# Row 0's chain between the edge blocks and the node loop: own buffers, sources of the additions, transposes, fused row steps

**Profiler page.** One profiled execution on the slowest core, in us unless ns is written; L12 is line 12 of the kernel. 1 busy time (PEld: TensorE's weight loads), 2 busy tenths in 40 slices (PEclk: granted clock), 3 DMA queues, 4 the chain that ended last, 5 costly groups with the idle time before them and its releaser, 6 DMA issues.

```text
span 1206.3 us, 18925 instructions
## 1 busy us (share of the span) xinstructions
PE 1138.5 (94%) x5347; PEld 911.1 (76%) x5347; DVE 820.4 (68%) x1646; ACT 849.1 (70%) x1373; POOL 622.4 (52%) x740
## 2 busy tenths in 40 slices
PE   1989999999999999998689999999999999999997
PEld 1768888888888888876435688888888888888885
DVE  3775767767576675466547577777777777677757
ACT  3577767777686766755347688878787887878772
POOL 6452351424424151212102377878777787878776
PEclk9989999999999999998678999999999999999999
DMA  7789542414234141274230545656665565656424
GB/s 199 221 301 367 136 93 53 94 36 90 58 70 97 32 96 27 28 176 65 37 76 18 152 109 158 179 151 178 167 167 143 143 182 154 182 167 173 126 76 143
DMA packets 86283, 154.42 MB, mean 128 GB/s; under 512 B 45592, under 2 KB 48862, under 8 KB 78605
## 3 DMA queue, kind: packets, MB, share of 16 engines
q1 hardware_dynamic: 51676, 122.96, 36.7%
q0 software_dynamic: 34560, 30.90, 12.8%
HBM read 100.68 MB, written 52.97 MB: 127 GB/s over the span
## 4 chain that ended last, share of the span: by engine, by line
PE 88%; DVE 5%; ACT 3%; issue 2%; DMA 1%; POOL 1%; DVEq 0%; SPq 0%; ACTq 0%; POOLq 0%
PE bank L1858 34%; PE bank L2172 18%; PE bank L1900 18%; PE bank L1862 6%; PE bank L2168 3%; PE bank L2233 1%; PE bank L2123 1%; PE bank L1910 1%; PE bank L2114 1%; DMA rows<-in_x_dram,src_cur 1%; PE bank L1955 1%; PE bank L2016 1%; PE bank L1956 1%; PE bank L2104 1%; DVE Pex L1681 1%
## 5 line engine op out<-in xcount | busy, mean ns | idle before, releaser
L745 POOL DMA_INDIRECT message_sums<-zsum,sum_row_i x36 | 74.3, 2064 | 213.1 <-DMA message_sums<-zsum,sum_row_i 142.3
L1858 PE MATMUL bank<-W4h,uTh 128*125 128x512 f32 x320 | 132.6, 414 | 0.0
L2172 PE MATMUL bank<-xTh,W3ah 128*128 128x500 f32 x320 | 131.8, 412 | 0.0
L867 POOL TENSOR_TENSOR xnb<-xraw,b_bc 125x512 f32<-125x512 f32 x80 | 103.6, 1295 | 48.8 <-DVE Pex L1681 48.8
L1858 PE MATMUL bank<-W4h,uTl 128*125 128x512 f32 x320 | 126.9, 396 | 0.0
L1858 PE MATMUL bank<-W4l,uTh 128*125 128x512 f32 x320 | 126.7, 396 | 0.0
L2172 PE MATMUL bank<-xTh,W3al 128*128 128x500 f32 x320 | 126.2, 394 | 0.0
L2172 PE MATMUL bank<-xTl,W3ah 128*128 128x500 f32 x320 | 125.5, 392 | 0.0
L1900 PE MATMUL bank<-fTh,W1h 128*128 128x500 f32 x324 | 125.5, 387 | 0.0
L1187 ACT ACTIVATE mish<-bank 128x500 f32<-128x500 f32 x80 | 47.0, 588 | 99.2 <-PE bank L2172 99.1
L1900 PE MATMUL bank<-fTh,W1l 128*128 128x500 f32 x288 | 112.2, 389 | 0.0
(11 more groups left out here) (320 smaller groups left out, 3288.1 us busy)
## 6 DMA issues: line engine op xcount, KB each, us to landing
message_sums<-b_bc SPq DMA_DIRECT2D x20, 1024.0 KB, 12.6
xraw<-in_x_dram SPq DMA_DIRECT2D x40, 448.0 KB
agg<-message_sums SPq DMA_DIRECT2D x20, 896.0 KB
ob<-in_x_dram SPq DMA_DIRECT2D x20, 896.0 KB
out_dram<-ob SPq DMA_DIRECT2D x19, 896.0 KB
steps_in<-sums_by_time SPq DMA_DIRECT2D x60, 62.5 KB
attr<-in_edge_attr_dram SPq DMA_DIRECT2D x20, 125.0 KB
drow_i<-in_dst_dram SPq DMA_DIRECT2D x10, 244.1 KB
```

Of the source, the lines that this page charges most:

```text
L745: nc.gpsimd.indirect_dma_start(message_sums[:, :], bass.IndirectOffsetOnAxis(ap=(sum_row_last if last else sum_row_i)[:, q:q + 1], axis=0) ...
L867: nc.gpsimd.tensor_tensor(xnb[:, c, w, :], xraw[:, c, w, :], b4_bc[:, :], ALU.add).then_inc(s["xnb_done"], 1)
L1858: op = nc.tensor.matmul(to, l, r, start=(m == 0), stop=(m == len(passes) - 1))
L2172: op = nc.tensor.matmul(banks[m][:, 0:R], l, r, start=False, stop=(n == len(passes) - 1))
```

**Timings so far.**

| what | before |
|---|---|
| time, median of 3 runs (lowest to highest) | 1208.97 us (1205.86 to 1212.9) |
| time and span of the profiled execution | 1208.13 us, 1206.3 us |
| busy TensorE, VectorE, ScalarE, GpSimd | 1138.5, 820.4, 849.1, 622.4 us |
| chain that ended last, TensorE's share | 88% |
| 480 to 559 us: TensorE busy, granted clock | 77.03 us, 1.00 |
| 559 to 577 us: TensorE busy, granted clock | 14.79 us, 0.72 |
| 577 to 618 us: TensorE busy, granted clock | 26.13 us, 0.58 |
| 618 to 660 us: TensorE busy, granted clock | 38.33 us, 0.93 |
| 660 to 760 us: TensorE busy, granted clock | 97.52 us, 0.99 |

**Reference program.**

```python
x = x + gnn(layernorm(x), (src, dst), edge_attr)     # 10000 x 512, 5000 edges
x = x + ffn(layernorm(x))                            # an ODE over the rows

def gnn(x, edge_index, edge_attr):
    src, dst = edge_index
    h = mish(concat([x[src], x[dst], edge_attr]) @ W1 + b1)
    messages = mish(h @ W2 + b2)
    agg = segment_sum(messages, dst, num_segments=x.shape[0])
    u = mish(concat([x, agg]) @ W3 + b3)
    y = x + u @ W4 + b4
    return (y - mean(y)) * rsqrt(var(y) + 1e-5) * gamma + beta

def ffn(x):                      # starts from row 0 alone: y0 = x[0]
    f = lambda z: tanh(tanh(z @ fW1.T + fb1) @ fW2.T + fb2) @ fW3.T + fb3
    # 9999 RK4 steps of dt = 1/9999 from y0; row t of the result is y after t steps
```

**Change tried.** The last edge block gets own high and low halves for tiles 2 and 3 (`zh_last`, `zl_last`). Row 125 is added from the bank and not from ScalarE's copy of it, and that copy comes behind the addition. TensorE does one product part of row 0 (`row_part`) ahead of the combines, one after the second and two after the last. Rows 96 to 125 of `b3_bc` and `y0` are turned by transposes instead of matmuls with one column. The three row steps of the normalisation become two `scalar_tensor_tensor`. The three low parts are spread over three iterations, and the wide product stands behind the second product of an iteration.

```diff
         last_sums.close()
+        last_halves = region("last_halves", 8192)
+        sb = sb_in(last_halves)
+        zh_last = sb("zh_last", [P, 2, D], f32r)
+        zl_last = sb("zl_last", [P, 2, D], f32r)
+        last_halves.close()
         row_early = region("row_early", 104448)
...
         TURNED = (4, 5, 6, 7)
+
+        def z_halves(q, at):
+
+            return (zh[:, q % 2, :], zl[:, q % 2, :]) if at is None or q < 2 else (zh_last[:, q - 2, :], zl_last[:, q - 2, :])
+
         SUM_LAG = 3
...
                 act.wait_ge(s["z_up"], S * i + q + 1)
-                if not (first and q < 2):
+                if not (first and q < 2) and (at is None or q < 2):
...
                 bank = banks[4 + q % 2 if at is None else at]
-                nc.scalar.activation(zh[:, q % 2, :], bank[0:P, :], ACT.Copy).then_inc(s["z_hi"], 1)
+                nc.scalar.activation(z_halves(q, at)[0], bank[0:P, :], ACT.Copy).then_inc(s["z_hi"], 1)
...
                     act.wait_ge(s["scattered"], 16 * (S * (i - 1) + q + 1))
+                if at is not None:
+                    act.wait_ge(s["row0_sum"], S * i + q + 1)
                 bank = banks[4 + q % 2 if at is None else at]
...
-            z_high(NE - 1, 0, at=LAST[0])
-            z_high(NE - 1, 1, at=LAST[1])
-            for q in range(2, S):
+            for q in range(S):
                 z_high(NE - 1, q, at=LAST[q])
-                sums_out(NE - 1, q - 2, at=LAST[q - 2])
-            for q in range(S - 2, S):
+            for q in range(S):
                 sums_out(NE - 1, q, at=LAST[q])
...
-            def row0_add(i, q, first=False, of=zsum):
+            def row0_add(i, q, first=False, at=None):
...
                     dve.wait_ge(s["table_filled"], 16 * FILLS)
-                dve.wait_ge(s["c_out"], S * i + q + 1)
+                dve.wait_ge(s["c_out" if at is None else "c_up"], S * i + q + 1)
                 if not first:
                     wait_apart(dve, s["row0_sum"], S * i + q)
-                nc.vector.tensor_tensor(b3_bc[96:P + 1, :], b3_bc[96:P + 1, :], of[96:P + 1, q, :], ALU.add).then_inc(s["row0_sum"], 1)
+                of = zsum[96:P + 1, q, :] if at is None else banks[at][96:P + 1, :]
+                nc.vector.tensor_tensor(b3_bc[96:P + 1, :], b3_bc[96:P + 1, :], of, ALU.add).then_inc(s["row0_sum"], 1)
...
                 bank = banks[4 + q % 2 if at is None else at]
-                nc.vector.tensor_tensor(zl[:, q % 2, :], bank[0:P, :], zh[:, q % 2, :].bitcast(f32),
-                                        ALU.subtract).then_inc(s["z_lo"], 1)
+                high, low = z_halves(q, at)
+                nc.vector.tensor_tensor(low, bank[0:P, :], high.bitcast(f32), ALU.subtract).then_inc(s["z_lo"], 1)
...
             nc.vector.tensor_tensor(sum_row_last[:, :], sum_row[:, :], dcol_f[:, :], ALU.add).then_inc(s["sumrow_made"], 1)
-            z_low(NE - 1, 0, LAST[0])
-            z_low(NE - 1, 1, LAST[1])
-            for q in range(2, S):
+            for q in range(S):
                 z_low(NE - 1, q, LAST[q])
-                row0_add(NE - 1, q - 2, of=zsum_last)
-            for q in range(S - 2, S):
-                row0_add(NE - 1, q, of=zsum_last)
+            for q in range(S):
+                row0_add(NE - 1, q, at=LAST[q])
             row_wait(8)
...
             row_wait(10)
-            nc.vector.tensor_tensor(row_cols[:, 2, :], banks[2][:, 0:KD], row_cols[:, 1, :], ALU.add).then_inc(s["row_steps"], 1)
+            row_sum = banks[2][:, 0:KD * 32].rearrange("p (k c) -> p k c", k=KD)[:, :, P - 96]
+            nc.vector.tensor_tensor(row_cols[:, 2, :], row_sum, row_cols[:, 1, :], ALU.add).then_inc(s["row_steps"], 1)
             row_wait(12)
...
             nc.vector.bn_aggr(row_mv[:, 1, :], row_st[:, 1, :]).then_inc(s["row_steps"], 1)
+            row_wait(21)
+            nc.vector.scalar_tensor_tensor(row_y[:, :], row_y[:, :], row_mv[:, 1, 0:1], gamma_bc[0:1, :],
+                                           ALU.subtract, ALU.mult).then_inc(s["row_sides"], 1)
+            dve.wait_ge(s["row_sides"], 4)
             row_wait(23)
-            nc.vector.tensor_scalar(row_y[:, :], row_y[:, :], row_mv[:, 1, 0:1], row_s[:, 1, 1:2],
-                                    ALU.subtract, ALU.mult).then_inc(s["row_steps"], 1)
-            row_wait(24)
-            nc.vector.tensor_tensor(row_y[:, :], row_y[:, :], gamma_bc[0:1, :], ALU.mult).then_inc(s["row_steps"], 1)
-            row_wait(25)
-            nc.vector.tensor_tensor(y0_x1[:, :], row_y[:, :], row_x_beta[:, :], ALU.add).then_inc(s["y0_stat"], 1)
+            nc.vector.scalar_tensor_tensor(y0_x1[:, :], row_y[:, :], row_s[:, 1, 1:2], row_x_beta[:, :],
+                                           ALU.mult, ALU.add).then_inc(s["y0_stat"], 1)
             dve.wait_ge(s["y0_stat"], 1)
...
-            def parts_low():
-                dve.wait_ge(s["rhs_hi"], 2)
-                nc.vector.tensor_tensor(steps_rhs[2 * H:3 * H, :], steps_in[2 * H:3 * H, :],
-                                        steps_rhs[2 * H:3 * H, :].bitcast(f32), ALU.subtract).then_inc(s["rhs_lo"], 1)
-                nc.vector.tensor_tensor(b3_parts(2).bitcast(f32r), b3_parts(0), b3_parts(1), ALU.subtract).then_inc(s["rhs_lo"], 1)
-                dve.wait_ge(s["rhs_hi"], 3)
-                nc.vector.tensor_tensor(b3_parts(4).bitcast(f32r), y0_beta[:, :], b3_parts(3), ALU.subtract).then_inc(s["rhs_lo"], 1)
+            def part_low(n):
+                dve.wait_ge(s["rhs_hi"], max(n, 1) + 1)
+                if n == 0:
+                    nc.vector.tensor_tensor(steps_rhs[2 * H:3 * H, :], steps_in[2 * H:3 * H, :],
+                                            steps_rhs[2 * H:3 * H, :].bitcast(f32), ALU.subtract).then_inc(s["rhs_lo"], 1)
+                if n == 1:
+                    nc.vector.tensor_tensor(b3_parts(2).bitcast(f32r), b3_parts(0), b3_parts(1), ALU.subtract).then_inc(s["rhs_lo"], 1)
+                if n == 2:
+                    nc.vector.tensor_tensor(b3_parts(4).bitcast(f32r), y0_beta[:, :], b3_parts(3), ALU.subtract).then_inc(s["rhs_lo"], 1)
...
                 x_low(0, it, it + 1, TURNED[it])
-                if it == 0:
-                    parts_low()
+                if it < 3:
+                    part_low(it)
                 if it == S - 1:
...
                 bank = banks[4 + q % 2 if at is None else at][0:P + 1, :]
-                nc.tensor.matmul(bank, same[:, q, :], zh[:, q % 2, :], start=True, stop=False)
-                nc.tensor.matmul(bank, same[:, q, :], zl[:, q % 2, :], start=False, stop=True).then_inc(s["c_up"], 1)
+                high, low = z_halves(q, at)
+                nc.tensor.matmul(bank, same[:, q, :], high, start=True, stop=False)
+                nc.tensor.matmul(bank, same[:, q, :], low, start=False, stop=True).then_inc(s["c_up"], 1)
...
             row_part(0)
-            row_part(1)
             for q in range(S):
...
                 if q == 1:
-                    row_part(2)
+                    row_part(1)
+            row_part(2)
             row_part(3)
...
             pe.wait_ge(s["row0_sum"], S * NE)
-            to_columns(b3_bc[96:P + 1, :], ident[96:P + 1, P:P + 1], 2, (s["row_steps"], 9))
+            pe.wait_ge(s["row_steps"], 9)
+            for k in range(KD):
+                op = nc.tensor.transpose(banks[2][:, k * 32:k * 32 + P + 1 - 96], b3_bc[96:P + 1, k * 128:(k + 1) * 128],
+                                         ident[96:P + 1, 96:P + 1])
+            op.then_inc(s["row_steps"], 1)
             pe.wait_ge(s["row_steps"], 17)
...
             for k in range(KD):
-                op = nc.tensor.matmul(banks[2][:, k:k + 1], y0[:, k * 128:(k + 1) * 128], one_col[0:1, :], start=True, stop=True)
+                op = nc.tensor.transpose(banks[2][:, k:k + 1], y0[:, k * 128:(k + 1) * 128], ident[0:1, 0:1])
             op.then_inc(s["y0T_up"], 1)
...
                 nc.tensor.matmul(banks[0][0:H, 0:NQ], V[0:KV, :], rule[:, :], start=True, stop=True).then_inc(s["q_a"], 1)
+                wait_apart(pe, s["q_g"], it + 1)
+                nc.tensor.matmul(banks[1][0:H, 0:G * NQ].rearrange("h (g c) -> h g c", g=G), fW2[0:H, 0:H],
+                                 gq[:, :].unsqueeze(1).to_broadcast([H, G, NQ]), start=True, stop=True).then_inc(s["q_w"], 1)
                 if isinstance(it, int):
...
                         op.then_inc(s["wide_up"], 1)
-                wait_apart(pe, s["q_g"], it + 1)
-                nc.tensor.matmul(banks[1][0:H, 0:G * NQ].rearrange("h (g c) -> h g c", g=G), fW2[0:H, 0:H],
-                                 gq[:, :].unsqueeze(1).to_broadcast([H, G, NQ]), start=True, stop=True).then_inc(s["q_w"], 1)
                 wait_apart(pe, s["q_h"], it + 1)
...
```

**After the run.** Faster: a run takes 0.69% less time than it did.

Over 14 executions of each, the changed kernel took 1199.99 us (1197.74 to 1205.79), the kernel before 1211.16 us (1203.71 to 1213.46). The ratio is 0.9931, with a 95% interval of 0.9912 to 0.995. By 1211.16 us that is 8.4 us (6.1 to 10.7) less; the two medians themselves are 11.2 us apart (a ratio of 0.9908) and the means 9.0 us, so the size of the gain is known to some 2 us at best. The forecast was 5.8 us less, and its range held the time, 0.5 us inside its lower end. The two spans of the profiled executions are 10.0 us apart (1206.3 and 1196.3 us).

The account below looks back on a forecast made before the run. Between TensorE-bound stretches, row 0's dependent chain binds from about 559 to 618 us. Gains of 2.0, 0.9 twice, 1.25, 0.65 and about 0.1 us sum to 5.8 us, giving 1203.2 us, range 1199.5 to 1207.5.

Parts of the forecast that it names:

- Where the chain binds: About 559 to 618 us: one dependent chain for row 0 binds; shortening it moves the whole node loop forward, nearly all kept.
- Own halves and additions from the bank: Before the turn of row 0's sums: lows done near 560.7, additions near 564.1, turn near 565.1 instead of 567.13; 2.0 us.
- the late product parts, not the additions, would bound the turn: Turn of row 0's sums: additions end near 564.1 us, TensorE's product parts bound until about 564.8 us.
- Turns by transposes: Turns of the sums and of y0 (583.81 us): four transposes replace eight matmuls of 1.83 us; 0.9 us gained at each.
- at the halved clock seen here four take about 0.95 us: At the turns: four transposes' time, scaled from sixteen that took 1.90 us at the fast clock.
- Row steps: Normalisation of row 0: one step hidden, two made one, leaving 0.70 us of 1.97 us; 1.25 us gained.
- one of three row steps hides behind GpSimd's power: Normalisation of row 0: one step runs beside GpSimd's power, part of the 1.25 us gain.
- Low parts dealt out and the wide product moved: Node loop iterations: one low part fits into each, 0.65 us gained; the moved wide product gives about 0.1 us.
- The way to the other side: TensorE's clock halves earlier under the product parts or rises later under the 6.1 us product: 1215 us; slower, chance 0.03.

**Why the prediction was right, and where it was not.**

**Main cause.** The kernel is faster because the chain of row 0, in which every engine waits for the one before it, got shorter by some 7 us, and the work behind it starts that much earlier: what comes behind takes 544.7 to 545.0 us in all eight traces. Cut into stretches, the two traces give 2.1 us for the additions of node 0's sums and the product parts beside them, 1.24 us for the turn of these sums from a row into columns, 0.60 us for the row steps of the normalisation, 2.32 us for the turn of y0 with the two products behind it, and 0.73 us for the iterations: 7.0 us, where 5.8 us were forecast. The timing, 8.4 us with an interval of 6.1 to 10.7 us, holds the 7.0 us. The 5.8 us lie just below it, though the median of 1199.99 us lay in the forecast range of 1199.5 to 1207.5 us. The total came near in part by luck: the turns and what follows them brought 1.8 us more than forecast, the row steps 0.65 us less. The time was 0.69% lower, and the forecast had held a gain of at most 0.5% for the likelier (0.57 against 0.40).

**Where the chain binds: right.** The forecast was that nothing in the node loop takes the gain back. It did not.

**Own halves and additions from the bank, 2.0 us: right.** 2.1 us between the two traces. With this part alone the kernel had a ratio of 0.9981 (2.3 us), though the interval (0.9954 to 1.0008) does not exclude none. The forecast that the late product parts, not the additions, would bound the turn held too: the additions ended at 562.90 us, the turn started at 563.86 us behind the parts.

**Turns by transposes, 0.9 us each: the direction right, the size too small.** The step that failed is "at the halved clock seen here four take about 0.95 us". At the halved clock (0.50 granted from 563.5 us) the turn of the sums took 0.60 us, and that gave 1.24 us. The estimate was scaled from transposes of 125 x 125 elements at the full clock; these are 30 x 30, and the traces show both kinds at both clocks: four of 125 x 125 took 0.59 us at the full clock and 1.07 us at the halved one (start of the node loop), four of 30 x 30 took 0.40 us (in the trace with the three row steps put back, where the clock was still full at this turn) and 0.60 us. So the smaller ones are cheaper, and the halved clock does not double them.

The second turn did not run at the halved clock at all: 0.41 us, and the products behind it ran at the full clock as well, 1.05 and 0.40 us where they had taken 1.86 and 0.59 us. The forecast held the clock for a property of the place. But the clock falls some time after TensorE's last burst, the turn of four tiles: here 2.2 us behind its end before the change, 5.1 and 5.3 us in the two traces after. From that end to the first V, the copy with which the iterations start, it was 8.2 us before and is 5.2 us now (fused steps 0.6, turn and products 2.3). The clock was full until these products were through in all three traces that have the transposes and the fused steps together; with the old steps and the new turn it fell under way, at 2.91 and 3.21 us from y0's turn to the first V; with the old turn and steps it was halved from the start, 4.72 us in both. A filler of ten unused matmuls ahead of y0 in the kernel before brought the same eight entries from 1.86 to 1.05 us, which shows the clock's price by itself. The clock fell even so, 1.6 us behind the start of y0's turn, and why is open: the length of the idle time alone does not decide it. The Trainium skill, "TensorE: Matmul & The Clock Gate", in the section "What's actually happening", calls the point at which the clock rises after a kernel's start "run-variable". In the eight traces here the fall varies in the same way.

**Row steps, 1.25 us: half of it.** The step that failed is "one of three row steps hides behind GpSimd's power", taken as free. The fused step ran on VectorE from 573.44 to 574.18 us, and GpSimd's first step on the variance, one element, started at 573.50 us and took 0.73 us instead of 0.18 us, until VectorE was done. That is 0.55 us of the missing 0.65 us; the rest is the last fused step, which took 0.74 us for the expected 0.70 us and started 0.12 us behind GpSimd's power where the old one had started 0.04 us behind it. With the three steps back the 0.18 us came back, and the chain was 0.60 us longer. The Trainium skill, "GPSIMD Engine Reference", section on specifications, has GpSimd's SBUF interfaces shared with VectorE, with contention when a VectorE instruction has two inputs in SBUF or runs in a two-port performance mode. The fused step has two inputs, the row and gamma, and the trace agrees: 0.73 us beside it, 0.18 us with VectorE idle. GpSimd's power, with VectorE idle beside it, kept its 0.58 us. Not every VectorE step does this, and not only those with two tensors: at the start of the node loop a one-column step of GpSimd took 1.28 us instead of 0.19 us beside a 128 x 2500 `tensor_scalar` with one tensor, in all eight traces, and kept its 0.26 us beside the statistics (`bn_stats`) of one tile.

**Low parts dealt out and the wide product moved, 0.75 us: right.** 0.73 us, and 20.12 to 20.19 us in the four traces that have them against 20.83 to 20.89 us in the four others, from the first V to the end of the iterations. The iteration that had held all three low parts went from 2.72 to 2.10 us, which is 0.62 us of it; the rest is spread over the other iterations.

**The way to the other side** was that the clock would fall earlier or rise later. In the changed kernel it fell 5.4 us behind the first product part instead of 6.2 us, and nothing was lost: the product parts were all but through, and the row product took 5.69 us for 6.13 us. With the own halves, the additions from the bank and the new order alone it fell after 4.9 us, under the late product parts, and the turn came 0.37 us later (6.19 us behind the first part for 5.82 us). Over the eight traces it fell 4.5 to 7.9 us behind the first part, with both orders of the parts. So this way exists, but it cost tenths of a microsecond and not the gain. Over eight traces the row product took 5.06 to 6.34 us, whatever the kernel.

**What is chance.** Of the 10.0 us between the first two profiled spans, 3.1 us are not the change's: 1.16 us ahead of the stretch, 0.44 us at the row product, and 1.46 us at the start of the node loop, where the clock was halved before and full after. In a second trace of the changed kernel that last stretch took 6.61 us, as in the kernel before (6.62 us), and the start of the stretch lay 7.6 us later. The stage of 128 x 500 tiles, which the change does not touch, took 44.0 to 45.6 us. A single pair of traces would have told a gain of 10.0 us. Of the 2.32 us at y0, 0.64 us are the fewer entries (1.05 us with the filler, 0.41 us now, both at the full clock) and the other 1.7 us the clock. It was halved there in both traces with the old turn and the old steps, but since it can also fall on the way, with the same operations ahead of it, how much of the 1.7 us the change brings on average stays open.

**What to carry to other kernels.**

On a chain of small dependent operations, count what each engine waits for and move the rest behind or beside it, but check what runs beside: here a VectorE instruction held up even a one-element step of GpSimd until it ended itself (0.73 us for 0.18 us). Shorten the distance from the last burst of matmuls to the next ones: in the three traces in which the chain reached the first V 5.2 to 5.3 us behind the burst the products ran at the full clock, in the four in which it took 6.4 to 8.2 us they lost it under way or before. The gain was more than that of the operations left out. Where the border lies was not measured. Before a difference of a few microseconds between two traces is put down to a change, cut both at the same operations, and trace one kernel twice.

**What the hardware showed that I had not expected.**

- GpSimd, one element: 0.73 us beside a 1x512 `scalar_tensor_tensor` of VectorE with two SBUF tensors, 0.18 us with VectorE idle; one column, 1.28 us beside a 128 x 2500 `tensor_scalar` with one tensor, 0.19 us with VectorE idle.
- The clock falls at no fixed distance: 2.2 to 5.3 us behind the end of the same 16 transposes, over the seven traces without the filler.
- Eight entries of 128x128 weights with one column take 1.05 us at the full clock and 1.86 us at the halved one, hardly more than their weight loads (0.97 and 1.77 us), and the halved clock nearly doubles them. Four transposes of 30 x 30 elements took 0.40 and 0.60 us.
